# Two pre-activation convolutions: GpSimd subtracts for part of the lower halves of the first image, and the chunks of x are placed otherwise

## What was changed

For 35 of the 65 groups of image 0 in layer 0 (`shared`: the odd ones from 5 to 31, and from 33 on those that 3 does not divide), ScalarE scales the group in place after it has made the higher half, and GpSimd subtracts the higher half from it; VectorE leaves those out. Their buffers and the matmuls wait for GpSimd's semaphore. The 14 steps that take two chunks of image 1 are steps 32 to 45 and no longer steps 0 to 13; all chunks still end at step 49.

```diff
@@ schedule
     for t in range(T - 14):
-        for _ in range(2 if t < CHUNKS - T + 14 else 1):
+
+        for _ in range(2 if seam <= t < seam + CHUNKS - T + 14 else 1):
             put(chunks, t, (1, index))
             index += 1
@@ conv_preact_program
+    shared = [g for g in range(4, T + 1) if (g % 2 if g <= SEAM else g % 3)]
...
+        scaled = sem("scaled")
+        low_shared = sem("low_shared")
...
+        def lower_half(layer, image, g):
+
+            if layer == 0:
+                if image == 0 and g in shared:
+                    return low_shared, shared.index(g) + 1
+                at = place(0, image, g)
+                return low_done[0], at + 1 - sum(h <= at for h in shared)
+            return low_done[1], place(1, image, g) + 1
@@ load (sync)
-                        sp.wait_ge(low_done[l], place(l, before.image, before.index) + 1)
+                        sp.wait_ge(*lower_half(l, before.image, before.index))
@@ split_high (scalar)
                     nc.scalar.activation(half_of(l, b, g, 0), source(l, b, g), ACT.Identity,
                                          scale=factor[:, l, b % 2:b % 2 + 1]).then_inc(high_done[l], 1)
+                    if (l, b) == (0, 0) and g in shared:
+
+                        nc.scalar.activation(source(0, 0, g), source(0, 0, g), ACT.Identity,
+                                             scale=factor[:, 0, 0:1]).then_inc(scaled, 1)
@@ convolve (tensor)
                         if g in new and part == 2:
-                            pe.wait_ge(low_done[l], place(l, b, g) + 1)
+                            pe.wait_ge(*lower_half(l, b, g))
@@ split_low (vector)
                 for g in new_groups(k):
+                    if (l, b) == (0, 0) and g in shared:
+                        continue
                     dve.wait_ge(high_done[l], place(l, b, g) + 1)
@@ gpsimd
+            def split_low(k):
+                for g in new_groups(k):
+                    if g in shared:
+                        pool.wait_ge(scaled, shared.index(g) + 1)
+                        nc.gpsimd.tensor_tensor(half_of(0, 0, g, 1), source(0, 0, g), half_of(0, 0, g, 0),
+                                                ALU.subtract).then_inc(low_shared, 1)
...
             for n, k in enumerate(tasks):
                 store(n, k)
+                if tasks[n + LOOK:n + LOOK + 1] and tasks[n + LOOK][:2] == (0, 0):
+                    split_low(tasks[n + LOOK])
                 if n + 2 < len(tasks) and tasks[n + 2].layer == 1:
                     take_rim(tasks[n + 2])
                 if n + LOOK + 1 < len(tasks) and tasks[n + LOOK + 1].layer == 0:
                     pad(tasks[n + LOOK + 1])
```

## The computation

```python
def _gn(v, G=4, eps=1e-5):
    B_, C_, H_, W_ = v.shape
    g = v.reshape(B_, G, C_ // G, H_, W_)
    m = jnp.mean(g, axis=(2, 3, 4), keepdims=True)
    s = jnp.var(g, axis=(2, 3, 4), keepdims=True)
    return ((g - m) / jnp.sqrt(s + eps)).reshape(v.shape)

x = x + _L0_conv_ref(_gn(x), L0_conv_weight, L0_conv_bias)   # 3x3, padding 1
x = x + _L1_conv_ref(_gn(x), L1_conv_weight, L1_conv_bias)   # 3x3, padding 1
return x
```

## Where the time went without the edit

| | before |
|---|---|
| time, median of 3 runs | 3049.16 us (3047.43 to 3052.67) |
| time of the profiled execution | 3051.59 us |
| its span | 3049.8 us |
| busy: PE, PEld, DVE, ACT, POOL | 91%, 55%, 88%, 76%, 29% |
| chain that ended last: DMA, PE, DVE, ACT, POOL | 34%, 33%, 22%, 5%, 2% |
| one group of x, one chunk, one tile of y | 513.0 KB, 512.0 KB, 512.0 KB |

### One profiled run, no edit

How to read it: one execution, slowest core, us unless ns; L and a number is a source line. 1 busy time by engine, 2 the same in 40 slices (tenths; PEclk the granted TensorE clock), 3 DMA queues, 4 the chain that set the end, 5 groups by cost and what they waited for, 6 DMA issues and landing times.

```text
span 3049.8 us, 112905 instructions
## 1 busy us (share of the span) xinstructions
PE 2765.3 (91%) x50080; PEld 1671.7 (55%) x50080; DVE 2670.5 (88%) x3639; ACT 2303.7 (76%) x2097; POOL 870.4 (29%) x2365
## 2 busy tenths in 40 slices
PE   0477889999999999999999999999999999999998
PEld 0233455546555565545655565555655556779776
DVE  8899999988999889988999989999899998777643
ACT  0256678877888778877888878888778788888887
POOL 0111123223332333223332233322332233332332
PEclk9999999999999999999999999999999999999999
DMA  9799699999999999999999999999999999879768
GB/s 392 306 414 362 205 344 416 380 377 343 400 405 386 360 347 416 376 378 353 363 416 383 402 333 389 415 376 375 339 405 401 381 366 328 308 253 306 278 253 337
DMA packets 301401, 1095.43 MB, mean 359 GB/s; under 512 B 34160, under 2 KB 34416, under 8 KB 300912
## 3 DMA queue, kind: packets, MB, share of 16 engines
q1 hardware_dynamic: 187904, 680.09, 60.6%
q0 software_dynamic: 112000, 407.42, 33.1%
q10 hardware_dynamic: 1008, 0.69, 0.1%
HBM read 680.70 MB, written 407.37 MB: 357 GB/s over the span
## 4 chain that ended last, share of the span: by engine, by line
DMA 34%; PE 33%; DVE 22%; ACT 5%; issue 2%; POOL 2%; SPq 0%; ACTq 0%; DVEq 0%
PE conv L525 33%; DMA ins<-x 30%; DVE split L755 9%; DVE x_moments L599 6%; DVE y_moments L767 4%; ACT split L422 3%; DMA y<-outs 3%; ACT outs L455 1%; POOL ins L807 1%; DMA y_cache<-x_rows 1%; DMA ins<-y 1%; DVE mv_y L620 0%; SPq L350 0%; DVE mv_x L614 0%; ACT y_cache L455 0%
## 5 line engine op out<-in xcount | busy, mean ns | idle before, releaser
L525 PE MATMUL conv<-split,w_high 64*64 64x512 f16 x32768 | 2236.1, 379 | 145.5 <-POOL split L820 79.6
L525 PEld LDWEIGHTS conv<-split,w_high 64*64 64x64 f16 x32768 | 1087.9, 107 | 879.5 <-issue 134.7
L525 PE MATMUL conv<-split,w_low 64*64 64x512 f16 x16384 | 1291.1, 378 | 0.0
L755 DVE SCALAR_TENSOR_TENSOR split<-ins,factor,split 128x1026 f16<-128x1026 f32 (+1 forms) x784 | 1000.7, 1279 | 277.3 <-ACT split L422 262.7
L422 ACT ACTIVATE split<-ins,factor 128x1026 f16<-128x1026 f32 (+1 forms) x784 | 896.1, 1144 | 411.8 <-POOL ins L807 330.9
L455 ACT ACTIVATE outs<-conv,shift,undo 128x1024 f32<-128x1024 f32 x760 | 909.4, 1197 | 146.6 <-PE conv L525 122.4
L525 PEld LDWEIGHTS conv<-split,w_low 64*64 64x64 f16 x16384 | 562.7, 107 | 340.8 <-issue 6.4
L599 DVE BATCH_NORM_STATS2 x_moments<-y_cache 128x6 f32<-128x512 f32 x940 | 596.1, 679 | 8.5 <-DMA y_cache<-x_rows 8.1
L807 POOL TENSOR_TENSOR ins<-ins,pads 128x4 f32<-128x4 f32 x520 | 215.5, 415 | 1190.2 <-DMA ins<-x 1097.4
L835 POOL DMA_DIRECT2D out<-outs x512 | 289.1, 565 | 573.8 <-ACT outs L455 558.8
L755 DVE SCALAR_TENSOR_TENSOR split<-y_cache,factor,split 128x1024 f16<-128x1024 f32 x256 | 324.6, 1270 | 40.3 <-ACT split L422 40.3
(11 more groups left out here) (68 smaller groups left out, 324.9 us busy)
## 6 DMA issues: line engine op xcount, KB each, us to landing
ins<-x SPq DMA_DIRECT2D x520, 513.0 KB, 7.7
out<-outs POOLq DMA_DIRECT2D x512, 512.0 KB, 7.3
y_cache<-x_rows SPq DMA_DIRECT2D x470, 512.0 KB, 9.4
y<-outs POOLq DMA_DIRECT2D x256, 512.0 KB, 7.9
ins<-y SPq DMA_DIRECT2D x256, 512.0 KB, 6.8
ins<-x_rows SPq DMA_DIRECT2D x42, 512.0 KB, 7.2
y_end<-y_cache POOLq DMA_DIRECT2D x8, 512.0 KB, 7.5
ins<-y_end SPq DMA_DIRECT2D x8, 256.0 KB, 5.9
```

The lines of the kernel that those rows point to most:

```text
L525: last = pe.matmul(conv[lane * HALF:(lane + 1) * HALF, n % 2, h, :], weights[l][ks, b % 2, of, dg, dn, :], split[ks, slot, half, lane, dn: ...
L755: nc.vector.scalar_tensor_tensor(half_of(l, b, g, 1), source(l, b, g), factor[:, l, b % 2:b % 2 + 1], half_of(l, b, g, 0), ALU.mult, ALU.s ...
```

## Expected

Bounds: DMA in steps 0 to 31, VectorE from about 34, ScalarE behind step 50. Saved 17 us, 6 back, 3 saved, perhaps 2 worse: about 12 to 15 us saved, so 3036 us, range 3022 to 3046.

## On the chip

The kernel needs nearly the same time, 0.33% more.

| | before | after |
|---|---|---|
| time, median | 3050.91 us (8 runs, 3044.14 to 3057.88) | 3063.89 us (8 runs, 3058.00 to 3067.28) |
| ratio after to before, 95% interval | | 1.0033 (1.0023 to 1.0044) |
| span of the profiled execution | 3049.8 us | 3062.8 us |

The change made the kernel 0.33% slower, about 10 us by the ratio (13 us between the two medians). The forecast was a saving of 13 us.

A forecast was written before the change was run, and what follows sets the result against it.

The forecast's parts named there:

- the saving in steps 0 to 13: Image 0, layer 0: moving fourteen chunks away cuts these DMA-bound steps from 5.1 to 3.8 us, about 17 us saved.
- GpSimd fits: Subtracting 1026 columns takes GpSimd about 3.2 us; one subtraction in two steps, later in two of three, fits.
- steps 46 to 50 at 2.8 us each: These steps of image 0, layer 0 drop from 3.57 to about 2.8 us, 3 us saved.
- ScalarE's busy time as the limit of steps 51 to 63: Behind step 50 ScalarE limits at 3.1 us a step, about what those steps take now, perhaps 2 us worse.
- the price of two chunks in steps 32 to 45: With two chunks these steps take 4.0 us of VectorE work against 3.6, so 6 us go back.
- The rival that the prediction named: Subtraction takes 6.4 us, GpSimd 4.6 us a step from step 32; 31 steps lose 40 us; 3082 us; slower: 0.08.

## Looking back

### Why the prediction was wrong

The kernel got 0.33% slower (ratio to before 1.0033, 1.0023 to 1.0044), against a forecast of 13 us faster.

**The main cause is two waits that the forecast put at nothing, each worth about 9 us.** The first is an order on GpSimd. Before ScalarE can make the higher half of a group, GpSimd must pad it, an addition of 0.2 us. After the change GpSimd subtracts for the group before (2.04 us) ahead of that pad, and the subtraction itself waits until ScalarE has scaled its group. The evacuation for which TensorE waits, ScalarE's copy of a finished tile out of PSUM, stands behind the higher half in ScalarE's order. With nothing changed but the pad ahead of the subtraction from step 46 on, the ratio fell from 1.0033 to 1.0002 (0.9986 to 1.0018). The second wait is the ring of four places for the chunks. With eight places and nothing else changed the ratio fell to 1.0004 (0.9992 to 1.0016), and with both edits to 0.9973 (0.9964 to 0.9983).

**The sharing loses by that order alone.** Sharing the lower halves without moving any chunk made the kernel 0.59% slower (1.0042 to 1.0076); the same sharing with the pad ahead of the subtraction from step 30 on made it 0.23% faster than the kernel before (0.9966 to 0.9989). Operations and counts were the same in both. From step 32 to step 63 ScalarE's wait for the pads fell from 24.8 to 2.6 us.

**Right: the saving in steps 0 to 13.** The forecast said that these steps, DMA-bound at two chunks each, would drop from 5.1 to 3.8 us, 17 us in all. They took 53.3 us against 71.2. Steps 14 to 31, which it left alone, took 2.1 us more.

**Wrong: "GpSimd fits".** The forecast put GpSimd's 3.2 us for a subtraction against the time of a step and found room. The subtraction was even cheaper, 2.04 us. But room in an engine's busy time says nothing of what waits behind it. The forecast had steps 46 to 50 at 2.8 us each, and ScalarE's busy time as the limit of steps 51 to 63, 3.1 us each. Steps 46 to 50 took 3.84 us, steps 51 to 63 took 4.32. The order lengthens steps 46 to 58: they took 49.2 us (46.7 before), and with the pad put first 38.4 us, 2.95 a step. Behind them, in step 59, stands a wait that was there before and that the forecast's 3.1 us a step left out, TensorE's for the weights of the next image: 7.4 us after, 2.7 before. Steps 51 to 63 had taken 3.66 us each before the change, not 3.1. Why that wait got longer is not shown; it was 7.4 us with the pad put first as well.

**Wrong: the price of two chunks in steps 32 to 45.** This is the largest miss of the sum. The forecast priced these steps at VectorE's work, 4.0 us against 3.6 before, 6 us given back. They took 4.94 us against 3.27, and 23.4 us were given back. Before the change they were cheaper than VectorE's 3.57 us because four of the steps from 34 to 38 took only 2.4 to 2.6 us each, when the load-bound stretch had ended (DMA share 1.03 from 220 to 260 us, 0.89 from 260 to 300 us). After it, the ring of four chunks holds only two steps of two: SyncE waits for an older chunk's moments, and the loads of x behind it go out late. With eight places and nothing else changed the steps took 4.12 us. With the pad put first from step 46 on as well they took 4.01, the price that was forecast; the DMA engines were as full as VectorE then (share 1.03; VectorE 48.3 of 50 us), so that it is not shown which of the two sets it. What the order on GpSimd costs in these steps when they carry two chunks was not run; with one chunk each they took 52.7 us with the subtraction first and 42.3 with the pad first.

**The moved chunks win nothing that these runs can show.** Without any sharing, the time was 0.9994 of before (0.9980 to 1.0007): 17.5 us won in steps 0 to 31, and 20.9 us lost in steps 32 to 45, where VectorE is full (50.00 of 50 us) at 4.76 us a step; some 4 us come back in steps 46 to 63. The moved load left one full resource for another. The sharing was to make room there. But the sharing alone, with the pad put first, reached 0.9977 (0.9966 to 0.9989), and with the moved chunks and eight places besides 0.9973: no difference that can be told.

**With both waits taken away** the kernel took 3042.91 us. That is 8 us of the 13 that were forecast: the parts of the forecast were there, behind two waits that it hadn't looked for. What is missing is mostly steps 32 to 45, at 56.1 us against 45.8 before, where 6 us had been set down.

The rival that the prediction named, a subtraction of 6.4 us that fills GpSimd from step 32 on, gave the right sign for a wrong reason. The lesson is in the two profiles: from 265 to 305 us of the kernel after, no engine was full, and the steps were as long as the loop of waits through them.

### What to carry to other kernels

Before work goes to an idle engine, read that engine's program order: what stands behind the new operation, who waits for that, and what those hold up in turn. Put the short operation that others wait for (here a pad of 0.2 us) ahead of the long one that only has to be done a few steps later. When loads are bunched into fewer steps, count the places of their ring in steps: four places are two steps of two, and where one engine issues all loads in program order, a load that waits for its place holds up every other load behind it.

### What the runs showed of the hardware

GpSimd's subtraction of 128 x 1026 (f32 less f16 into f16) took 2.04 us, 1.99 ns a column. The operation from which it had been estimated, one row plus a scalar per partition, took 1.59 us for 511 columns, 3.1 ns a column: one large operand was the dearer form here.

The Trainium skill, "GPSIMD Engine Reference", section "Elementwise — side-by-side cycle accounting", states about 2.6 cycles an element for two inputs. At the 1.2 GHz of that page's sums that makes an estimate of 2.2 us for 1026 columns; the trace, with 2.04, is a little below (times of GpSimd in the profile are rough).

A tiny operation of VectorE with two tensor inputs can be held for a whole GpSimd subtraction. In the kernel after, this one takes 0.16 to 0.17 us for the other images, and took 2.07 us when it began 0.07 us after a subtraction (another, at 349.00 us, took 1.99 us):

```profile
353.43 2.13 POOL L841 TENSOR_TENSOR split<-ins,split 128x1026 f16<-128x1026 f32 x1 [2.30 <-ACT ins L442]
353.50 2.07 DVE L695 TENSOR_TENSOR tmp<-tmp 128x4 f32<-128x4 f32 x1
```

The moments, with one input, were not held (0.68 us for one on the average, beside a subtraction and otherwise). The Trainium skill, "SBUF — State Buffer", section "Who interferes with whom", states this: "A DVE instruction with two SBUF inputs contends with a GpSimd instruction that reads SBUF". One with at most one such input, outside its modes that use two ports, doesn't, it says; the trace agrees. The held operations stand in the chain that makes the weights of the next image, and TensorE waited 7.4 us for the end of that chain. What the two holds, 3.7 us together, cost the kernel is not shown: the wait was 7.4 us in every run with subtractions, and without any it was 2.7 us in the kernel before and 4.4 us with the chunks moved.
